# A four-layer transformer on eight cores: the same steps in another order, with other dummy matmuls

### What is the reference?

```python
# L0: ada-LN, rope, self attention (16 heads of 8) with a mask, cross attention
#     on 77 context rows, gated MLP
x = x + g_msa * (attn(rope(q), rope(k), v, mask) @ attn_out_W)
x = x + g_x * (attn(xc @ cq_W, ctx @ ck_W, ctx @ cv_W) @ co_W)
x = x + g_mlp * (gelu(xm @ mlp_W1 + mlp_b1) @ mlp_W2 + mlp_b2)
# L1: attention on the context with one head, router, three experts, gate
x = x + g * (routed @ out_w + out_b)
# L2: cross attention with 16 heads of 8
x = x + (attn(q, k, v) @ Wp + bp)
# L3: self attention, cross attention, MLP, all with 16 heads of 8 and ada-LN
x = x + gate_a * (self_attention(modulate(ln(x))) @ W_proj + b_proj)
x = x + (cross_attention(ln(x), context) @ W_cproj + b_cproj)
x = x + gate_m * (gelu(modulate(ln(x)) @ W_mlp1 + b_mlp1) @ W_mlp2 + b_mlp2)
```

### What was edited?

The three strings are new. No step is added or taken away, and no other line differs. The number of dummies goes from 101 to 144.

```diff
 MERGE = (
-    "ddaabacbcfbacfebaaeaaaababbbbaabbbaaaabebaaabcbabbebhhdhhghbbhgghghlfhiggihgigfhihgihfihjlligjghhifjllgigjggkjiliikgcldi"
...
+    "adadfabbbcafccbfaeaeaabaabbabbabababaaaaacbbabbbdbbahhhhhegbhegghhghgbilgliililghfgihiihkgflhjjgliljkghhgkijkjfilkmhflml"
...
 FILL_OF = (
-    "002030000d00000040000220000001000000000000000000000000000000000000000000000000000000000000000000000000000000000000000300"
-    "0000000000000000000000000000002000010000000220000000000000000000100000003000012000000000000000000010001300000520e0000006"
-    "000020000000000000000000000001000000020210142000000000000000310130000200")
+    "000000000j00000800003000000000000000000000000000000000000000000000000000000000000000000000000000000000000000000000200001"
+    "0000000000000000000000000000001004000400200000000000200000000000000033000130000000000000000000000200025000000830k0000008"
+    "000033000000000000000200000000000000020320253000000000000000420150000300")
```

More of the change, by code:

```diff
@@ L262 @@
 MERGE = (
-    "ddaabacbcfbacfebaaeaaaababbbbaabbbaaaabebaaabcbabbebhhdhhghbbhgghghlfhiggihgigfhihgihfihjlligjghhifjllgigjggkjiliikgcldi"
-    "lfjifkjiifcjklkmdljjkmlkmkalmlkcamldamamkdklmnklammdkanmknkannadmfkmhhhmfmmnnnngnghigifbbgibbjbbicbjfjbcallakllfmkckafmk"
-    "mamcaanannababbbafabaabcafcbababacababababaaabcaacbabababbaabababbaaabbbbbaabbabdabhhbbggidbhbbihbbgbgiiljlklljkjmmkkmmp"
-    "onpopnpoopnbopbpoobaababbaaaaabaaababbbbababaahbhhhghhghghhhgigighihgihghgijighgghiigjiiigjgigjiiiijjjjjjrqrrrqqrrqrqrqc"
@@ L267 @@
-    "rqrrrqqrqrqqqrrqrrqrrqrqrqrqrrqqqqqrqrqq")
+    "adadfabbbcafccbfaeaeaabaabbabbabababaaaaacbbabbbdbbahhhhhegbhegghhghgbilgliililghfgihiihkgflhjjgliljkghhgkijkjfilkmhflml"
+    "mgmgnkcigiljgfkliijlkkflinmikkdjmkljjlmkmnfammmnakccnaadmkkmmnadanammddadnnnhbhfhbbggbbhdbfiicbiggbcilllmfkklmjkjjckmfma"
+    "cnafnaanacbacbabbfabbaafbabaabbaababaababcababaabaaabaabbaaababbbbaabbbaaabbbbbbaabbahbhhhbbgigblillglgkkiimkmkjjmjmopnc"
+    "opoonpnopobppbcpobaabbabaaaaabaaaababbbbbbaaahdhbhhhghghhhhgggigihiihhhggigjgihighgiiijggigijjgjiijijijjjrqrrrqrqrrqrqrq"
@@ L269 @@
+    "cqrrrqqrqrqqqrrqrrqqrrrqqrrqqqrqqrqrrqqq")
 BANK_OF = (
-    "012010213402640206420642604260426042614624261462045624026214621462046201241026012406241241720462406204074504546012403640"
-    "674540120123010201301201020102312012013010201230120420120601020602470440120310101230120120460246024602406240624052602062"
-    "5062065012012010246045644010101201201201")
+    "012010213402640264026240624602460420645026502606420642601234620462462426462460246023402640124612321420102401201606020601"
+    "620160701201301201020120123010120130120101020120102024601206060234045045647570102340120120462406240624026402604520620625"
@@ L274 @@
+    "0602560012012010246045644010101201201201")
 FILL_OF = (
-    "002030000d00000040000220000001000000000000000000000000000000000000000000000000000000000000000000000000000000000000000300"
-    "0000000000000000000000000000002000010000000220000000000000000000100000003000012000000000000000000010001300000520e0000006"
-    "000020000000000000000000000001000000020210142000000000000000310130000200")
+    "000000000j00000800003000000000000000000000000000000000000000000000000000000000000000000000000000000000000000000000200001"
```

### What does the profiler show before the change?

One profiled execution on the slowest core, in us unless ns is written; L12 is line 12 of the kernel. 1 busy time (PEld: TensorE's weight loads), 2 busy tenths in 40 slices (PEclk: granted clock), 3 DMA queues, 4 the chain that ended last, 5 costly groups with the idle time before them and its releaser, 6 DMA issues.

```text
span 268.9 us, 7059 instructions; the slowest of 8 cores (262.2 to 268.9 us)
## 1 busy us (share of the span) xinstructions
PE 232.8 (87%) x2845; PEld 161.9 (60%) x2845; DVE 142.4 (53%) x360; ACT 131.4 (49%) x198; POOL 75.4 (28%) x180
## 2 busy tenths in 40 slices
PE   6795779999999999999997999798884679889786
PEld 5564345455765578677786788566772233467665
DVE  4773969986871332534434362843642995046240
ACT  2443226476557644285538855347340066922641
POOL 8157221225113111121226225321164232002020
PEclk9599989999889996899999999999997976999999
DMA  5666403123000312212200000000052000000000
GB/s 127 184 169 177 112 3 88 53 54 100 3 1 3 93 48 55 56 61 55 55 2 0 1 2 0 2 2 2 1 148 60 0 2 3 3 0 2 0 2 20
DMA packets 10548, 11.81 MB, mean 44 GB/s; under 512 B 2196, under 2 KB 7557, under 8 KB 10518
## 3 DMA queue, kind: packets, MB, share of 16 engines
q10 hardware_dynamic: 3024, 5.93, 8.2%
q1 hardware_dynamic: 6310, 3.76, 5.3%
q0 software_dynamic: 1184, 1.68, 2.1%
HBM read 6.90 MB, written 0.13 MB: 26 GB/s over the span
## 4 chain that ended last, share of the span: by engine, by line
PE 63%; DVE 13%; ACT 8%; issue 7%; DMA 5%; POOL 3%; SPq 0%; ACTq 0%; POOLq 0%; DVEq 0%
PE bank L1326 9%; DVE mx L993 7%; PE bank L1387 4%; PE bank L1299 4%; PE bank L1517 3%; PE bank L1338 3%; PE bank L1304 3%; PE bank L1364 3%; PE bank L1265 2%; ACT pr L757 2%; PE bank L1508 2%; PE bank L1268 2%; PE bank L1213 2%; PE bank L1235 2%; DMA x<-x 2%
## 5 line engine op out<-in xcount | busy, mean ns | idle before, releaser
L993 DVE TENSOR_REDUCE mx<-bank 128x2 f32<-128x1024 f32 x48 | 56.2, 1216 | 15.2 <-PE bank L1268 8.2
L746 ACT ACTIVATE pr<-bank 128x1024 f32<-128x1024 f32 x48 | 47.0, 1025 | 33.9 <-PE bank L1304 21.7
L1517 PE MATMUL bank<-ones 128*128 128x128 f32 x202 | 30.9, 289 | 1.6 <-DVE mx L993 1.4
L591 POOL TENSOR_TENSOR rstd<-var,eps_pow 128x2 f32<-128x2 f32 (+1 forms) x17 | 11.1, 653 | 74.9 <-DVE var L953 74.8
L1517 PEld LDWEIGHTS bank<-ones 128*128 128x128 f32 x202 | 26.8, 199 | 6.1 <-DVE mx L993 2.5
L1326 PE MATMUL bank<-pr,va 128*32 128x256 f32 x384 | 25.3, 394 | 0.0
L1006 DVE TENSOR_REDUCE xf<-bank 128x8 f32<-128x616 f32 x16 | 12.0, 794 | 9.4 <-PE bank L1343 5.3
L1265 PE MATMUL bank<-mask_q,identb 64*64 64x512 bf16 x64 | 13.1, 401 | 3.9 <-DMA qs<-qp 3.2
L1326 PEld LDWEIGHTS bank<-pr,va 128*32 128x32 f32 x384 | 10.8, 111 | 9.4 <-issue 3.0
L1021 DVE RECIPROCAL rec<-bank 128x16 f32<-128x16 f32 (+1 forms) x11 | 3.3, 299 | 23.4 <-PE bank L1398 23.4
L757 ACT ACTIVATE pr<-bank 77x2048 f32<-77x2048 f32 x6 | 11.2, 1874 | 9.2 <-PE bank L1374 9.2
(11 more groups left out here) (263 smaller groups left out, 482.5 us busy)
## 6 DMA issues: line engine op xcount, KB each, us to landing
held_last_w<-last_w ACTq DMA_DIRECT2D x4, 358.0 KB, 3.1
ks<-qp POOLq DMA_DIRECT2D x16, 64.0 KB, 2.1
ks<-qp SPq DMA_DIRECT2D x12, 64.0 KB, 2.5
qs<-qp SPq DMA_DIRECT2D x12, 64.0 KB, 2.3
held_late_w<-late_w ACTq DMA_DIRECT2D x2, 320.0 KB, 3.1
va<-setup_m ACTq DMA_DIRECT2D x2, 320.0 KB, 3.4
ks<-setup_o ACTq DMA_DIRECT2D x2, 298.5 KB, 3.0
qs<-qp POOLq DMA_DIRECT2D x9, 64.0 KB, 2.2
```

Source lines behind the costliest of these rows:

```text
L591: pool.tensor_tensor(rstd[s][:, i:i + n_], var[s][:, i:i + n_], eps_pow[:, 0:1].to_broadcast([P, n_]), ALU.pow).then_inc(pool_done, 1)
L746: act.activation(pr[:, at:at + 2, :], wide(k), ACT.Exp, scale=SCALE).then_inc(act_done, 1)
L993: dve.tensor_reduce(dst[:, :, g, qb], b[:, :, :], AX.X, ALU.max).then_inc(dve_done, 1)
L1517: pe.matmul(dummy[:, 0:P], ones[:, :], ones[:, :], start=True, stop=True)
```

### What were the times without the change?

| what | value |
|---|---|
| time, median of 3 runs | 270.06 us (267.86 to 272.41) |
| profiled execution, its own time | 270.7 us |
| its span (slowest core, core 3) | 268.9 us, cores 262.2 to 268.9 us |
| PE busy | 232.8 us (87%) |
| DVE, ACT, POOL busy | 53%, 49%, 28% |
| chain that ended last | PE 63%, DVE 13%, ACT 8%, issue 7%, DMA 5%, POOL 3% |
| dummy matmuls (line 1517) | 101, in 202 records, 30.9 us busy |
| granted clock, core 3 / core 1 | 0.943 / 0.967 (spans 268.9 / 262.2 us) |

### Faster or slower?

Slower: a run takes 1.3% more time than it did.

| what | before | after |
|---|---|---|
| time, median of 4 runs | 269.06 us (267.86 to 272.41) | 272.23 us (270.58 to 273.02) |
| ratio to before | 1 | 1.0127, 95% interval 1.0081 to 1.0172 |
| span of the profiled execution | 268.9 us, cores 262.2 to 268.9 | 268.8 us, cores 264.5 to 268.8 |
| mean of the eight spans | 265.0 us | 266.5 us |
| PE busy on the slowest core | 232.8 us (87%) | 242.2 us (90%) |

Some executions (of before the one of 272.41 us) ran in a slower state of the chip, with a lower clock on the cores of a die; the ratios leave them out, and so do the medians given for the experiments. A ratio is worked out from all the executions that count, so it differs a little from that of two medians.

A forecast was written before the change was run, and what follows sets the result against it. The prediction took TensorE to bound the kernel, with 63% of the chain that ended last against 13% for DVE. Its terms, 270.1 - 2 - 1.7 - 1 + 1, gave 266 us, with a range of 260 to 272 us.

The forecast's parts named there:

- A better clock in the last self attention: Ahead of the last attention: added dummies keep TensorE active, so the clock should fall less, 2 us back.
- The new order shifts half of the loss near 100 us: Busy stretch at 100 to 110 us, no dummies: half of 3.4 us lost to half speed returns, 1.7 us.
- A more even clock on the slowest core: Slowest core, core 3, mean clock 0.943 and 268.9 us: a more even clock gives 1 us.
- Added dummies fit into their waits but for 1 us: Most of 9.7 us of added dummies lies in existing waits; a tenth misses them and costs 1 us.
- The five dummies taken from the start: At the kernel's start, where the clock is 0.54: the dummies taken away there count nothing.
- The way to a slower kernel that was named: Waits misplaced: half of 43 dummies on the path, 5 us, a new clock fall, 3 us; 278 us, chance 0.13.

The follow-up runs named there:

- e2_out: Not a run but an operation of the kernel: setup work of TensorE (L1156) whose results are needed only in later layers.

### Why was the prediction wrong?

The forecast was 266.0 us, a gain of 4.1 us on 270.1. The kernel took 272.23 us, against 269.06 us for the kernel before in the runs beside it: slower by 1.3%. (The terms add up to 266.4 us; 266 is that sum rounded.)

**The main cause is the new order itself, not the added dummies.** With the new order and exactly the 101 dummies of before, the kernel took 273.18 us against 269.28 us for the kernel before (medians; ratio 1.0158, 95% interval 1.0113 to 1.0203). With the new order and its dummies only in the first 163 of TensorE's 312 steps, and everything from there on as before, it took 272.63 us against 269.59 us (ratio 1.0110, 1.0059 to 1.0162); that alone comes close to the whole measured loss.

**Where the order loses: a wait that useful work had covered.** Before, TensorE did some 3 us of setup matmuls (`e2_out` and `bias_rows`, needed only in later layers) while VectorE and GpSimd computed lane 0's norm between layers 0 and 1. The new order does that work at about 118 us, and only lane 1's MLP matmuls, 1.9 us, are left to stand there. The stretch between two points where both orders have done the same steps (127 to 137 us) grew from 8.24 to 9.92 us at the full clock. It was 9.92 us with six dummies in it, with one and with none. TensorE's dummies and idle time in it grew from 0.34 us to 2.2 us, on all cores and with any dummies. Without dummies the trace shows the holes: 1.70 us for the norm and 0.52 us for the query projection. With them one sees four dummies and 0.80 us idle. This is the largest loss with a place, 1.7 us. That the moved setup work opened the hole is read from the traces; no run put that work back alone. Between the first scores and this stretch the order costs 1 to 2 us more: on cores that had 6.8 us at half speed there, 99.3 us became 101.2, and two such cores of the kernel with the new order in its second half only took 100.2 and 101.2. A better clock hid it (9.1 us at half speed became 5.1), and no single place was found for it.

**A better clock in the last self attention gives 2 us: wrong.** The clock did improve. Between the first scores of layer 3 and the end of that attention the time at half speed fell from 6.9 to 2.0 us per core. But the stretch took 30.5 us before and 30.5 us after. VectorE's row maxima limit it: from 209 to 216 us VectorE was busy all 7.00 us on six of the eight cores in either kernel, and 6.3 to 6.8 us on the other two. The forecast had seen this (DVE busy 7.48 of 9 us at the low clock) and counted 2 us all the same. What did come back is 0.9 us just ahead of it (14.0 to 13.1 us), in the part where TensorE waits for the DMA that copies the queries and keys into place. The new order with the 101 old dummies took 14.2 us there, and the old order with the 144 new ones 12.5 us, so this gain goes with the dummies.

**The new order shifts half of the loss near 100 us, 1.7 us: mis-sized, and paid for elsewhere.** Between 95 and 110 us the time at half speed fell from 4.7 to 3.4 us per core, worth at most 0.65 us. But 5.5 us at half speed appeared between about 137 and 192 us, where all eight cores had none before. On a core without such a fall this part takes 52.5 us, less than the 54.05 us of before; with 10.2 us at half speed it takes 55.1 to 55.6 us. The mean is 54.2 us, so the order's gain of 1.6 us there was given back to the clock. The total at half speed hardly moved, from 21.3 to 19.2 us per core.

**A more even clock on the slowest core, 1 us: wrong.** Mean clocks ran from 0.943 to 0.974 before and from 0.943 to 0.987 after; the slowest cores of the two profiles took 268.9 and 268.8 us, and over the four executions of after the slowest core took 268.8 to 271.2 us.

**Added dummies fit into their waits but for 1 us: right in kind.** Ahead of the first scores of layer 0 and layer 3 the waits shrank from 3.2 and 3.7 us to 2.0 and 3.0 us, so the dummies there fit. The five dummies taken from the start were counted as nothing; the first scores came 0.3 us later. In the last tile, ten more dummies cost 0.35 us (24.16 to 24.51 us). And they are needed: without any dummy the new order took 279.9 us, with 75.5 us at half speed per core, and without the 35 dummies of the middle 275.47 us. This refutes the theory that the traces first suggested, that in the new order the added dummies were the loss. What the forecast missed is that a set of dummies suits one order only: the new dummies in the old order took 274.55 us (ratio 1.0226).

The step that failed is thus the reading of the change as dummies plus a clock. The order was counted with a gain of 1.7 us and no cost, and no row was read for what useful work stood in the waits before. The range, 260 to 272 us, missed the time by 0.2 us. The way to a slower kernel that was named, foreseen waits that are not where the new order has them, came nearest, but at 278 us it was much too large. Its first part was not what happened: the waits are there, and new ones were opened. Its second part, a new fall of the clock in a dense stretch, did come, between 137 and 192 us; it was priced at 3 us and cost 1.7 (54.2 us on average against 52.5 on the core without it).

The Trainium skill, in TensorE: Matmul & The Clock Gate, section What's actually happening, says that the gate's window runs free, so that the same kernel sees different numbers of cold matmuls from run to run. The traces agree with that: two kernels with the same TensorE steps and dummies up to the 163rd step had 14.1 and 19.6 us at half speed up to there. Cores differ as well: in one execution, from 138 to 145 us, core 6 ran at 0.50 and core 5 at 1.00 with the same program.

### What carries over to other kernels?

Before an order is changed to hold a clock, list what useful work fills each wait of the old one. Work that nothing waits for soon is a better filler than dummies: both keep TensorE busy, but dummies don't shorten what is left to do. Count a gain in clock only in stretches where TensorE is what ends last, and price an order and its dummies together: here the old order became 2.3% slower with the dummies of the new one. And before a stretch is called unchanged, compare it on cores with the same time at half speed.

### What was not expected of the hardware?

The clock fell while TensorE was nearly always busy. Core 6 of the changed kernel was busy 9.95 of the 11 us ahead of 138 us, with no idle time longer than 0.80 us among them, and then ran at 0.50 for the whole of the next 7 us. Between about 137 and 192 us dummies lowered such falls (15.2 us at half speed without the 35 of the middle, 5.5 us with them) but did not end them. What sets them off in so busy a stretch stays open; no run here isolates it. Open as well is how much the second half of the new order costs. Behind the first half of before the kernel was 1.0% slower, but in the one execution with a trace half of the delay stood there before the second half began (2.3 us of 4.4). Behind that point the clock was low for 6.8 us on seven of its eight cores, between 139 and 152 us, and longer on the eighth.
